# A three-part decoder block on eight cores: 26 transposes of a step's tiles moved from TensorE to DMAs within SBUF, and all orders written anew

### What does this kernel compute?

```python
def reference(x, ctx, Wqg, Wkv, Wo, ls_iaw, ls_hws, gamma, ...):
    # attention: 16 heads, DK 64, DV 128; here per sequence of 256 rows, 512 columns
    qg, kv = split_heads(x @ Wqg), split_heads(x @ Wkv)
    queries, gates = qg[..., :64], qg[..., 64:]
    keys, values = l2norm(kv[..., :64]), l2norm(kv[..., 64:])
    sim = einsum('bhid,bhjd->bhij', l2norm(queries), keys)
    r = 1 / (exp(ls_iaw) + 1)
    attn = square(relu(1 - r * (1 - sim)))
    out = tanh_norm(einsum('bhij,bhjd->bhid', attn, values)) * tanh(silu(gates))
    x = layernorm(x + (out * exp(ls_hws)).reshape(...) @ Wo)
    x = layernorm(x + cross_attention(x, ctx, ctx, gamma))     # 8 heads over the columns
    x = layernorm(x + ffn(x, fp4 weights decoded with scales)) # hidden size 1408
```

### Which lines change?

**Transposes.** For the queries and keys of steps 1 to 7 (QK_MOVED) and the gated outputs of steps 0 to 5 (O_MOVED), TensorE's eight transposes and VectorE's copy of a tile are left out. In their place SyncE issues one transposing DMA from qk_n to qkT (move_qk), or from o_n to oT (move_o), 128 rows of 1024 f16 elements each: 26 DMAs. Step 0's queries and keys and the outputs of steps 6 and 7 stay with TensorE. move_qk waits for the tile's halves and for scores of the step before; move_o waits for both pairs of the step's output and for project_out of the same tile of the step before, which now raises a semaphore for each tile (s_po) in place of s_y. The engines that waited for a transpose (ScalarE before it writes the next step's keys, TensorE ahead of scores and project_out) wait for the DMA's semaphore; VectorE's output waits for the landing of the step before; ScalarE's split of wo waits for the last project_out that reads the slot.

**Orders.** The lists of all five engines are written anew, over all three phases, with the same calls otherwise. (16 calls of cross_weigh that issue no instruction are gone from TensorE's.) On TensorE, a projection of step 1 now stands ahead of step 0's transposes, and the projections of steps 6 and 7 and project_out of 4 and 5 are mixed otherwise. On SyncE, x of the second sequence, two context loads and two stacks come earlier.

```diff
@@ -214,7 +214,9 @@
     s_o = sem("output_split")
     s_tro = sem("output_transposed")
     s_oT = sem("oT_ready")
-    s_y = sem("y_ready")
+    s_oTd = [sem(f"oT_moved{t}") for t in range(TT)]
+    s_qkTd = [sem(f"qkT_moved{t}") for t in range(TT)]
+    s_po = [sem(f"output_projected{t}") for t in range(TT)]
     s_z = sem("residual_added")
     s_st = sem("row_stats")
     s_mv = sem("row_moments")
@@ -232,6 +234,8 @@
     ENDS = [i == S - 1 or ORDER[i + 1][1] != ORDER[i][1] for i in range(S)]
     RESIDUALS = [sum(ENDS[:i]) for i in range(S + 1)]
     assert ENDS[S - 3] and ORDER[S - 3][1] == 0
+    QK_MOVED, O_MOVED = range(1, S), range(6)
+    LAST_OF = {k: max(i for i in range(S) if ORDER[i][0] == k) for k in range(NG)}
     LAST = {b: max(i for i in range(S) if ORDER[i][1] == b) for b in range(B)}
 
 
@@ -255,6 +259,31 @@
 
     def chunk_bank(s, kind, t):
         return first_bank(kind, t) if s == 0 else pp[t]
+
+    def copied_qk(a):
+        return TT * sum(i not in QK_MOVED for i in range(a))
+
+    def copied_o(u):
+        return TT * sum(i not in O_MOVED for i in range(u))
+
+    def qk_read(eng, a, t):
+
+        if a in QK_MOVED:
+            eng.wait_ge(s_qkTd[t], 16 * sum(i in QK_MOVED for i in range(a + 1)))
+        else:
+            eng.wait_ge(s_tqk, copied_qk(a) + t + 1)
+
+    def qkT_made(eng, a, t):
+        if a in QK_MOVED:
+            qk_read(eng, a, t)
+        else:
+            eng.wait_ge(s_qkT, copied_qk(a) + t + 1)
+
+    def oT_made(eng, u, t):
+        if u in O_MOVED:
+            eng.wait_ge(s_oTd[t], 16 * sum(i in O_MOVED for i in range(u + 1)))
+        else:
+            eng.wait_ge(s_oT, copied_o(u) + t + 1)
 
     def stage_pieces(kind, i, kt, m, n):
 
@@ -307,7 +336,21 @@
         def load_scales():
             fw.load_scales(sp)
 
-        return load_x, load_ls, load_weights, load_scales, load_gate_up, load_down, load_down_scales
+        def move_qk(a, t):
+            sp.wait_ge(s_klo, TT * a + t + 1)
+            sp.wait_ge(s_nat, TT * a + t + 1)
+            after(sp, s_sim, 2 * a)
+            sp.dma_start_transpose(qkT[:].rearrange("p a c t -> p (a c) t")[:, :, t * P:(t + 1) * P],
+                                   qk_n[:, t].rearrange("p a c -> p (a c)")).then_inc(s_qkTd[t], 16)
+
+        def move_o(u, t):
+            sp.wait_ge(s_o, 2 * u + 2)
+            after(sp, s_po[t], u)
+            sp.dma_start_transpose(oT[:].rearrange("p a h t -> p (a h) t")[:, :, t * P:(t + 1) * P],
+                                   o_n[:, t].rearrange("p a c -> p (a c)")).then_inc(s_oTd[t], 16)
+
+        return (load_x, load_ls, load_weights, load_scales, load_gate_up, load_down, load_down_scales, move_qk,
+                move_o)
 
     def tensor(pe):
         def broadcast_ls():
@@ -370,12 +413,12 @@
             pe.wait_ge(s_nat, TT * s + t + 1)
 
             if t == 1:
-                pe.wait_ge(s_qkT, TT * s + 1)
+                pe.wait_ge(s_qkT, copied_qk(s) + 1)
             elif out:
-                pe.wait_ge(s_oT, TT * (s - 1))
+                after(pe, s_oT, copied_o(s - 1))
             else:
                 pe.wait_ge(s_xT, TT * B)
-                after(pe, s_qkT, TT * s)
+                after(pe, s_qkT, copied_qk(s))
             for part in range(2):
                 for c in range(QK // P):
                     j = part * (QK // P) + c
@@ -385,7 +428,8 @@
 
         def scores(a, pair):
             if pair == 0:
-                pe.wait_ge(s_qkT, TT * a + 2)
+                for t in range(TT):
+                    qkT_made(pe, a, t)
             if a == 0 and pair == 0:
                 pe.wait_ge(s_raw, 4)
             after(pe, s_rel, 4 * a + 2 * pair)
@@ -421,11 +465,11 @@
                     pe.wait_ge(*bank_used)
 
             if t == 1:
-                pe.wait_ge(s_oT, TT * u + 1)
+                pe.wait_ge(s_oT, copied_o(u) + 1)
             elif attend:
-                pe.wait_ge(s_qkT, TT * (u + 2))
+                after(pe, s_qkT, copied_qk(u + 2))
             else:
-                pe.wait_ge(s_oT, TT * u)
+                after(pe, s_oT, copied_o(u))
             for part in range(2):
                 for h in range(HG):
                     j = part * HG + h
@@ -437,7 +481,7 @@
             k, b = ORDER[u]
             begins = u == 0 or ENDS[u - 1]
             if h == 0:
-                pe.wait_ge(s_oT, TT * u + t + 1)
+                oT_made(pe, u, t)
                 if OPENS[u]:
                     pe.wait_ge(s_wlo, STAGE_NO["wo", HG * (k + 1) - 1, 0, 0] + 1)
                 if u == 0:
@@ -448,8 +492,8 @@
                 ins = nc.tensor.matmul(y[t][:], oT[:, op, h, t * P:(t + 1) * P], wo[k % 2][:, wp, h, :],
                                        start=(begins and h == 0 and n == 0),
                                        stop=(ENDS[u] and h == HG - 1 and n == 2))
-            if ENDS[u] and t == TT - 1 and h == HG - 1:
-                ins.then_inc(s_y, 1)
+            if h == HG - 1:
+                ins.then_inc(s_po[t], 1)
 
         return (broadcast_ls, transpose_scales, transpose_x, project, project_slice, transpose_qk, scores, aggregate,
                 transpose_o, project_out)
@@ -464,6 +508,10 @@
 
         def split(n):
             act.wait_ge(s_stage[n % STAGES], 16 * (n // STAGES + 1))
+            kind, i, _, _ = ALL_STAGES[n]
+            if kind == "wo" and i % HG == 0 and i >= 2 * HG:
+                for t in range(TT):
+                    act.wait_ge(s_po[t], LAST_OF[i // HG - 2] + 1)
             for src, dst in stage_pieces(*ALL_STAGES[n], n):
                 ins = nc.scalar.activation(dst[HI], src, ACT.Copy, scale=WS)
             ins.then_inc(s_whi, 1)
@@ -479,7 +527,8 @@
             bank = chunk_bank(s, kind, t)
             nc.scalar.activation(sq[:, t, :], bank[:], ACT.Square).then_inc(s_sq, 1)
             if kind == 0:
-                after(act, s_tqk, TT * (s - 1) + t + 1)
+                if s > 0:
+                    qk_read(act, s - 1, t)
                 nc.scalar.activation(qk_n[:, t, HI, HG * DK:QK], bank[:, HG * DK:QK], ACT.Copy,
                                      scale=KS / WS).then_inc(s_khi, 1)
                 after(act, s_nat, TT * (s - 1) + t + 1)
@@ -534,7 +583,8 @@
                                  ACT.Copy).then_inc(s_xhi, 1)
 
         def copy_oT(u, t):
-            act.wait_ge(s_tro, TT * u + t + 1)
+            act.wait_ge(s_tro, copied_o(u) + t + 1)
+            after(act, s_po[t], u)
             nc.scalar.activation(oT[:].rearrange("p a h t -> p (a h) t")[:, :, t * P:(t + 1) * P],
                                  tr16.rearrange("p (j t) -> p j t", t=P), ACT.Copy).then_inc(s_oT, 1)
 
@@ -605,12 +655,14 @@
                                     xT[HI][:, :, b * T + t * P:b * T + (t + 1) * P], ALU.subtract).then_inc(s_xT, 1)
 
         def copy_qkT(a, t):
-            dve.wait_ge(s_tqk, TT * a + t + 1)
+            dve.wait_ge(s_tqk, copied_qk(a) + t + 1)
+            after(dve, s_sim, 2 * a)
             nc.vector.tensor_copy(qkT[:].rearrange("p a c t -> p (a c) t")[:, :, t * P:(t + 1) * P],
                                   tr16.rearrange("p (j t) -> p j t", t=P)).then_inc(s_qkT, 1)
 
         def copy_oT(u, t):
-            dve.wait_ge(s_tro, TT * u + t + 1)
+            dve.wait_ge(s_tro, copied_o(u) + t + 1)
+            after(dve, s_po[t], u)
             nc.vector.tensor_copy(oT[:].rearrange("p a h t -> p (a h) t")[:, :, t * P:(t + 1) * P],
                                   tr16.rearrange("p (j t) -> p j t", t=P)).then_inc(s_oT, 1)
 
@@ -674,6 +726,9 @@
             dve.wait_ge(s_agc, 2 * a + pair + 1)
             nc.vector.tensor_tensor(agg[:, pair], agg[:, pair], gate[:, a % 2, :, cols], ALU.mult).then_inc(s_om, 1)
             dve.wait_ge(s_om, 2 * a + pair + 1)
+            if pair == 0 and a - 1 in O_MOVED:
+                for t in range(TT):
+                    oT_made(dve, a - 1, t)
             nc.vector.tensor_copy(o_n[:, :, HI, cols], agg[:, pair]).then_inc(s_ohi, 1)
             dve.wait_ge(s_ohi, 2 * a + pair + 1)
             nc.vector.tensor_tensor(o_n[:, :, LO, cols], agg[:, pair], o_n[:, :, HI, cols],
@@ -681,9 +736,9 @@
 
         def residual(u):
             b = ORDER[u][1]
-            dve.wait_ge(s_y, RESIDUALS[u] + 1)
             after(dve, s_z, TT * RESIDUALS[u])
             for t in range(TT):
+                dve.wait_ge(s_po[t], u + 1)
                 nc.vector.scalar_tensor_tensor(out=xs[:, b, t, :], in0=y[t][:], scalar=1.0 / (WS * WS),
                                                in1=xs[:, b, t, :], op0=ALU.mult, op1=ALU.add).then_inc(s_z, 1)
 
...
```

SyncE's new list up to the end of the attention, with the first lines of the old one:

```diff
 
-            self_load_x(0); self_load_weights(0); self_load_ls(); self_load_weights(1); self_load_weights(2)
...
-            self_load_scales(); self_load_weights(6); self_load_weights(7); self_load_x(1)
-            self_load_weights(8); self_load_weights(10); self_load_weights(11); self_load_weights(9)
...
```

(23 more changed lines are left out.)

789 lines of the change are left out of this document (372 added, 417 removed).

### What does the profiler show before the change?

The page is one execution under the profiler, slowest core; times in us unless marked ns, Lnnn a source line. Parts: engine busy times, 40 slices in busy tenths (PEclk is TensorE's granted clock), DMA queues, the critical chain, the costliest instruction groups (busy, mean ns, idle before and its releaser), DMA issues.

```text
span 448.8 us, 7413 instructions; the slowest of 8 cores (443.9 to 448.8 us)
## 1 busy us (share of the span) xinstructions
PE 415.3 (93%) x2448; PEld 225.5 (50%) x2448; DVE 325.3 (72%) x724; ACT 291.2 (65%) x630; POOL 218.3 (49%) x248
## 2 busy tenths in 40 slices
PE   3979999999999999999999868989999999999990
PEld 1344564554744744644645544433434566667640
DVE  1664776467757575378576989988899558998984
ACT  4468958647677575327555382468989988778741
POOL 9131442372134045034333433275585998678852
PEclk9997888888888888889999989999999999999997
DMA  7740670204451431301102014001400000000002
GB/s 187 213 117 6 184 198 3 82 25 101 155 150 37 140 89 29 96 1 48 48 0 55 11 43 90 3 23 50 130 1 3 0 1 1 1 1 0 4 1 93
DMA packets 15698, 27.20 MB, mean 61 GB/s; under 512 B 2856, under 2 KB 7336, under 8 KB 15532
## 3 DMA queue, kind: packets, MB, share of 16 engines
q1 hardware_dynamic: 15660, 26.72, 21.4%
HBM read 22.50 MB, written 1.05 MB: 52 GB/s over the span
## 4 chain that ended last, share of the span: by engine, by line
PE 75%; DVE 14%; DMA 3%; issue 3%; ACT 2%; POOL 2%; SPq 0%; POOLq 0%; DVEq 0%; ACTq 0%
PE bank L352 27%; PE bank L448 8%; PE bank L1420 8%; PE bank L412 6%; PE bank L1435 4%; PE bank L1084 4%; DVE c_mx L1248 3%; PE bank L363 3%; PE bank L396 3%; PE bank L1075 3%; PE bank L1057 2%; PE bank L1099 2%; PE bank L382 2%; DMA r_stage<-in_w_kv 2%; PE bank L432 2%
## 5 line engine op out<-in xcount | busy, mean ns | idle before, releaser
L352 PE MATMUL bank<-r_w,r_x_parts 128*128 128x512 f16 x504 | 133.1, 423 | 0.0
L352 PEld LDWEIGHTS bank<-r_w,r_x_parts 128*128 128x128 f16 x504 | 52.6, 106 | 66.8 <-issue 51.4
L448 PE MATMUL bank<-r_wo,r_out_t 128*128 128x512 f16 x192 | 52.3, 408 | 0.0
L1230 POOL TENSOR_TENSOR r_v<-r_scores,r_v 128x512 f16<-128x512 f32 x32 | 38.4, 1214 | 27.8 <-ACT r_scores L1166 27.4
L557 POOL TENSOR_TENSOR a_rno<-a_ssq,a_neg_half 128x8 f32<-128x8 f32 x16 | 27.1, 1691 | 43.9 <-DVE a_ssq L623 43.8
L1248 DVE TENSOR_REDUCE c_mx<-bank 128x1 f32<-128x512 f32 x64 | 41.3, 682 | 5.7 <-PE bank L1057 5.7
L576 POOL TENSOR_TENSOR a_ari<-a_ass,a_neg_half 128x4 f32<-128x4 f32 x16 | 17.9, 1122 | 48.6 <-DVE a_ass L653 48.6
L1166 ACT ACTIVATE r_scores<-bank 128x512 f32<-128x512 f32 x64 | 37.3, 601 | 3.4 <-PE bank L1075 3.4
L597 DVE SCALAR_TENSOR_TENSOR r_w<-r_stage,r_w 128x256 f16<-128x256 f32 x64 | 32.1, 551 | 7.8 <-ACT r_w L468 7.7
L412 PE MATMUL bank<-r_v,r_scores 128*128 128x128 f32 x256 | 36.7, 305 | 0.6 <-ACT r_scores L512 0.6
L412 PEld LDWEIGHTS bank<-r_v,r_scores 128*128 128x128 f32 x256 | 35.5, 219 | 2.6 <-issue 1.2
(11 more groups left out here) (176 smaller groups left out, 857.1 us busy)
## 6 DMA issues: line engine op xcount, KB each, us to landing
r_stage<-in_w_qg SPq DMA_DIRECT2D x16, 384.0 KB, 4.9
r_stage<-in_w_kv SPq DMA_DIRECT2D x16, 384.0 KB, 4.3
r_stage<-in_w_o SPq DMA_DIRECT2D x16, 256.0 KB, 3.2
r_stacks<-r_ctx SPq DMA_DIRECT2D x48, 32.0 KB, 2.2
r_wo<-in_down_scales SPq DMA_DIRECT2D x1, 1408.0 KB, 7.3
xs<-in_x SPq DMA_DIRECT2D x2, 512.0 KB, 6.1
r_ctx<-in_ctx SPq DMA_DIRECT2D x4, 256.0 KB, 3.6
out<-r_stage SPq DMA_DIRECT2D x4, 256.0 KB, 2.2
```

The lines of the kernel that those rows point to most:

```text
L352: ins = nc.tensor.matmul(pp[t][:], xT[a][:, kt, b * T + t * P:b * T + (t + 1) * P], w[k % 2][:, c, kt, kind * 512:(kind + 1) * 512], start ...
L448: ins = nc.tensor.matmul(y[t][:], oT[:, op, h, t * P:(t + 1) * P], wo[k % 2][:, wp, h, :], start=(begins and h == 0 and n == 0), stop=(END ...
L1230: nc.gpsimd.tensor_tensor(w_lo[:, n, :], wgt[:, h % 2, lt, :], w_hi[:, n, :], ALU.subtract).then_inc(s_wlo, 1)
```

### How fast was the old version?

| | us |
|---|---|
| median of 3 timed runs | 425.47 (425.26 to 427.46) |
| profiled execution, span of the slowest core (core 2) | 448.8 |
| spans of the eight cores | 443.9 to 448.8 |
| busy of the span: TensorE, VectorE, ScalarE, GpSimd | 415.3, 325.3, 291.2, 218.3 |

### What happened to the run time?

The kernel now needs 2.5% less time.

The kernel after takes 415.93 us (median of 4 runs, 415.25 to 416.38), the kernel before 426.47 us in the same comparison (4 runs, 425.26 to 427.79). The ratio is 0.9745, 95% interval 0.9716 to 0.9775: faster by 10.5 us. In a later comparison on another chip it was 417.29 to 428.22 us, ratio 0.9737 (0.9703 to 0.9772).

The account below looks back on a forecast made before the run. TensorE was taken to bound the kernel up to 240 us, VectorE from there to 300. -11.9 + 1 + 1 = -9.9 us on a span of 448.8 gave 438.9, times 0.948 is 416.1 us; forecast 416 (409 to 422).

Parts of the forecast that it names:

- What is removed: TensorE loses 26 groups of eight transposes; 23 on the chain credited with 11.9 us, the last three with nothing.
- VectorE's copies at 0: VectorE loses 26 copies of 0.69 us, 17.9 us in all; none of it was credited.
- What is added: 26 transposing DMAs of 256 KB on SyncE's queue, each 3.5 us to landing and 2 us of engine time, landings hidden.
- New gaps, +1: New waits of engines on the moves' landings, in a stretch that had no gaps: 1 us allowed.
- step 6 with 8.6 us left: Tightest place for hiding a move: TensorE's work between projection and scores leaves 8.6 us for issue and landing.
- The queue at 0: Moves wait in SyncE's queue for VectorE's rows, weight loads behind them; SyncE has time, so priced at 0.
- The start, +1: 1 MB of loads and six stack DMAs go ahead of step 0's last weights: bounds -3 to +4, taken as +1 us.
- After 240 us at 0: Work of the two phases mixed anew from 240 us on: no more than 3 us either way, taken as 0.
- The scale by 0.948: Median timed run 425.47 us over the profiled span 448.8 us; the sum made on the span was multiplied by it.
- A: Rival, slower: blocks move one after another and fill the DMA engines from 60 to 240 us; time 449 or more, chance 0.18.
- B, no change: Rival: the saving up to 240 us is eaten at start, steps 6 and 7 and tail; time 424 us, chance 0.13.
- C, SyncE's order: Rival, a little slower: a move with late rows holds weight loads back beyond 18 us; time 428 to 430, chance 0.05.

Follow-up runs that it names:

- groups_only: The kernel after, moves kept, with 26 idle groups of eight transposes that nobody reads added on TensorE: 434.33 us, ratio to before 1.0170.
- neworder_pe: The kernel after with its new orders, but no moves and the 26 groups of transposes and their copies back: 427.8 us on cores at the full clock.
- no_move: The kernel after without the 26 moves, readers waiting for what feeds them: 441.04 us; 412.7 on cores at the full clock, where after has 412.8.
- moves_twice: The kernel after with each move made twice, the second once the first has landed, readers waiting for the second: 493.36 us, ratio to before 1.1508.
- moves_waited: The kernel after, each move made once, but SyncE waits for its landing before its next DMA: 447.78 and 446.74 us, ratio to before 1.0466.
- start_late: The kernel after with the loads of x's second half and context behind step 0's weights, stackings later: 421.80 us, ratio to before 0.9844.
- moves_four: The kernel after with each move made four times one after another, readers waiting for the last: 646.18 us, ratio to before 1.5078.

### Why the prediction held, and where its steps missed

The forecast was 416 us (the sum gave 416.1), the result 415.93. The mechanism was right: TensorE's transposes are what was gained, and the moves are hidden. That the number agrees to 0.2 us is luck: the sum gave -9.4 us at the median's scale (9.9 x 0.948) from a base of 425.47, measured were -10.5 from 426.47, and steps of it were off and offset each other.

- **What is removed.** Right in mechanism, and in the full-clock size of 0.45 us a group that I named beside the sum; the sizes of groups_only fit a TensorE that pays it whole. Two errors in the term offset each other. The sum took 0.52 us for most groups and scaled it by 0.948, but 0.45 is 0.87 of 0.52: 23 groups came to 11.3 us where the full clock has 10.4. And I left out the last three groups as lying in TensorE's room; with all 26 it is 11.7 us. VectorE's copies at 0: neworder_pe and groups_only agree with it. Waits for bank 7, 3.5 us in neworder_pe, are not part of what before lost. Its own rows show little of them:

```profile
PE bank L382 <- DVE r_scores L609: 0.9, 1, 0.9
...
PE bank L432 <- DVE r_out_t L614: 0.2, 1, 0.2
```

The 0.9 us belongs to step 0, whose transposes stay. These rows are of the lower clock; what the waits were at the full clock no run shows.
- **What is added.** I took 3.5 us to landing and 2 us of engine time. Measured are 3.2 to 3.3 us, and of engine time (32.8% of 414.6 less 21.4% of 448.8) / 26 = 1.5 us. The DMA share rose by 0.23, a little over the 0.2 that I had set.
- **New gaps, +1.** One wait of 0.94 us; no_move says that all moves together cost less than the 1 us that chips differ by. Two steps behind the term missed. I took step 6 with 8.6 us left for the tightest place and had looked at the scores alone: the gated outputs are the tight ones, step 3's came late at once, and TensorE stood six times for r_out_t in moves_twice. And I counted the hiding from the rows being ready. The first move of step 6 was issued at 179.16 us, when scores of step 5 had ended (at 179.06), though its rows were ready at 176.1. What held it back was the last reader of the tile that it overwrites, a wait that stands in the diff and not in my sum.
- **The queue at 0.** Right in size, wrong in its reason. I had each move wait for VectorE's rows, and argued from 80.1 us of waiting for slots that SyncE has time. In after 45.6 us of its waits with a move at the head end with TensorE's scores or project_out of the step before, 7.4 with VectorE's keys and queries and 7.6 with its outputs, and the waits for slots of w are down to 24.3. (A wait counts by what came last; in the longest one the rows came 3.1 us before scores ended.) moves_waited turned 46.9 us of standing into 30 us of kernel. So idle time of this queue was no room; what counts is what is behind the head when it stands. In after the two longest holds come when the last weight load has been issued, and up to then no hold that TensorE ended is over 5.1 us. That is what kept the term at 0.
- **The start, +1.** Mis-sized. The first transposes of x's second half come at 33.36 us, had 28.76: 4.6 us later, over the 4 that I had named as the sign of a wrong start, and TensorE has done 3 us less by 34 us. The bounds were -3 to +4, so by this mark it lay 0.6 us outside. The cause that I gave, 1 MB of loads ahead of the weights, is only half of it: start_late put them behind the weights, and the second half of x was then late.
- **After 240 us at 0.** Right in sum. From the last weight load into TensorE of step 7's projections (255.4 us before, 221.2 after) to the end it is 193.4 us in both, so all of the gain lies ahead of that. Within that stretch before lost 1.54 us to VectorE's copy of step 7's tile, which is gone:

```profile
257.94 0.83 PE L396 MATMUL bank<-r_scores 64*128 64x256 f16 x12 [1.54 <-DVE r_scores L609]
```

Something else took as much. The granted clock from 230 to 250 us is 0.82 in after, where it was 1.00 in before; whether that is it no run shows.
- **What offset the start.** 11.7 us of groups less some 4 at the start and 1 for the late move would be 7; measured are 10.6. neworder_pe shows that other parts of the new orders pay: it lies 5.6 us above before, 3.5 of it waits for bank 7, so that without these the new orders cost 2.1 us with the late start in them. -11.7 + 2.1 = -9.6 comes within 1 us of the measured change. (The 5.6 rests on six cores of before.) So the orders win some 2 us elsewhere; where stays open.
- **The scale by 0.948.** It stood for the clock without my saying so. For the whole span it was right: cores at 0.90 to 0.92 and at the full clock differ by 446.4 to 423.4 in before, a ratio of 0.948. For the groups it was not, as said above.

**The rivals.** A fell: 1.5 us of engine time for a move, against a turning point of 4.7, and no_move shows no cost beyond the 1 us that chips differ by. Eight blocks of 128x128 landed in 3.3 us. The Trainium skill, VectorE: DVE Perf Modes, The three transpose paths, has 1309 ns for one 128x128 block by DMA; by the trace eight of them don't go one after another at that price, and the measurement decides. The Trainium skill, DMA: Bandwidth & Descriptors, Latency and other measured facts, has 261 GB/s for a transposing DMA, an estimate of 1.0 us of engine time for 256 KB; the trace gives 1.5, half as much again. B, no change, did not come, though its +4 at the start did. C, SyncE's order, did not come in this kernel, but the longest hold in after, 17.5 us, lies just under the 18 us at which I had it decide, and moves_waited shows its mechanism, with ScalarE waiting for r_stage. At 0.05 its place in my thinking was too small for how near it lies. (Its span is 438.9 + 15 = 453.9 us by its own terms, not 452; its time of 430 stands at the upper end that I gave.)

### What carries over to other kernels?

In this kernel work taken off a full engine was worth what it took there, and where it shared a buffer with other work, the waits for the buffer came on top. What replaced it on a DMA queue was free only where the orders left it room twice over: between the start of the move and its reader, and in the queue for what stands behind. Before moving work to a queue, read both for every kind of tile that is moved, ask which reader of the old contents holds the move back, and don't take a queue's idle time for room. And scale a profile by its granted clock before comparing it with another.

### What was not expected of the hardware?

The moves are many small packets: 43116 on the queue of after against 15660 in before, 27456 more for 26 moves, 1056 each, and 1.5 us of engine time a move. SyncE needs 1.25 us to issue one, against 0.38 us for a load of 256 KB. And on one chip the granted clock fell most in the kernels with long waits in a full stretch: moves_four, whose TensorE stood 104.0 us for r_out_t, was granted 0.80 to 0.83, moves_twice 0.91 to 0.92, after 0.97 and more. There a wait cost its own length and the clock's loss besides. Such waits are not the only thing that goes with a low clock: before, which has none from 60 to 230 us, was granted 0.90 to 0.92 on most cores of another chip.
